# Two attention accumulators in place of one, and edges ranked by source with running counts along rows

### What does this kernel compute?

```python
def gat_layer(x, src, dst, W, al, ar, b):            # run twice, 8 heads of 32
    feat = (x @ W).reshape(N, HEADS, HEAD_DIM)
    el = jnp.sum(feat * al[None], axis=-1)
    er = jnp.sum(feat * ar[None], axis=-1)
    e = el[src] + er[dst]
    e = jnp.where(e > 0, e, NEG_SLOPE * e)
    m = jax.ops.segment_max(e, dst, num_segments=N)
    a = jnp.exp(e - m[dst])
    denom = jax.ops.segment_sum(a, dst, num_segments=N)
    msg = feat[src] * (a / denom[dst])[:, :, None]
    out = jax.ops.segment_sum(msg, dst, num_segments=N)
    return jax.nn.relu(out + b).reshape(N, HID_DIM)

x = x + gat(gat(layernorm(x)))
x = x + experts_0(layernorm(x))                      # top 2 of 8
x = x + mean_layer(layernorm(x))                     # mean of norm(x)[dst] summed by src, two 256x256 products
x = x + experts_1(layernorm(x))                      # top 2 of 16, with a layernorm at its end
```

### What does the change do?

The accumulator becomes two: items with an odd number are added into the second one, so an add waits only for the add two before it, save at a chunk's start, where both tiles are weighted in one instruction of twice the size. The second accumulator is zeroed by GpSimd for each layer, and at the layer's end the two are added in five pieces of five node tiles, which alternate with the products that make the hidden rows. The sort is built anew: ScalarE makes the membership of one bucket per step (25 steps, two activations over 391 columns, the second of which also counts), two small matrix products give each partition's starting places, and then VectorE scans one bucket per step along its 391 columns and multiplies by the membership, and TensorE adds the 25 results up in one PSUM bank. The one long scan and the passes over pieces of 500 values leave. The sort's final work moves from step 66 of the loop to step 58.

```diff
--- before.py
+++ after.py
@@ -163,10 +163,11 @@
     sel_item = arena.take(2, CI)
     sel_head = arena.take(H)
     bias_T = arena.take(K)
-    acc = arena.take(NT, ROW)
-    acc_flat = acc.rearrange("p a b -> p (a b)")
+    both = arena.take(2, NT * ROW)
+    acc_flat, spare_flat = both[:, 0, :], both[:, 1, :]
+    acc, spare = (a.rearrange("p (t c) -> p t c", t=NT) for a in (acc_flat, spare_flat))
     lane_keys = acc_flat[:, 0:NC * (P + 2)].rearrange("p (k c) -> p k c", k=NC)
-    gat_base, arena.used = arena.used, arena.used - NT * ROW + NC * (P + 2)
+    gat_base, arena.used = arena.used, arena.used - 2 * NT * ROW + NC * (P + 2)
     part_i = arena.take(2, dtype=I32)
     part_f = arena.take(2)
     lane_masks = arena.take(2, NC)
@@ -248,6 +249,7 @@
                allow_small_or_imprecise_dtypes=True).then_inc(pool_set, 1)
         g.iota(tile_no, [[1, ET]], base=0, channel_multiplier=0,
                allow_small_or_imprecise_dtypes=True).then_inc(pool_set, 1)
+        g.memset(spare_flat, 0.0).then_inc(pool_set, 1)
         g.wait_ge(rows_landed, 16 * 5)
         g.wait_ge(items_ready, EDGE_TILES)
         for c in range(NIC):
...
-    member_words = ceil_div(N_COL * NT, 2)
-    sort_member = x_flat[:, 0:member_words].bitcast(BF16)[:, 0:N_COL * NT].rearrange("p (a b) -> p a b", a=N_COL)
-    sort_work = x_flat[:, member_words:member_words + 1024].rearrange("p (a b) -> p a b", a=2)
-    sort_tile = x_flat[:, member_words + 1024:member_words + 1024 + N_COL]
-    sort_prefix = arena.take(N_COL * NT + 1)
-    sort_small = arena.take(4, NT)
+    COL_STEP = N_COL + N_COL % 2
+    member_words = NT * COL_STEP // 2
+    sort_member = x_flat[:, 0:member_words].bitcast(BF16).rearrange("p (b c) -> p b c", b=NT)[:, :, 0:N_COL]
+    sort_squares = x_flat[:, member_words:member_words + 2 * COL_STEP].rearrange("p (a c) -> p a c", a=2)[:, :, 0:N_COL]
+    sort_tile = x_flat[:, member_words + 2 * COL_STEP:member_words + 2 * COL_STEP + N_COL]
+    sort_run = arena.take(2, N_COL)
+    sort_zeros = sort_run.rearrange("p a c -> p (a c)")[:, 0:NI]
+    sort_tri = arena.take(P)
+    sort_count = arena.take(NT)
+    sort_small = arena.take(5, NT)
...
@@ -622,7 +624,7 @@
         for s in range(NG):
             if layer == 0 and s == 4:
                 sort_sync_begin(q)
-            if layer == 0 and s == 4 + 3 * SQ + 2:
+            if layer == 0 and s == 4 + 2 * NT + 7:
                 sort_sync_end(q)
                 q.wait_ge(sort_ready, SORT_PLACES)
                 weights_sync(q, 1)
@@ -636,6 +638,9 @@
     def gat_gpsimd(g_, layer):
         if layer == 0:
             g_.wait_ge(items_ready, ITEMS)
+        else:
+            g_.wait_ge(vo.sem, merged_step[0])
+            g_.memset(spare_flat, 0.0).then_inc(pool_set, 1)
         for j in range(NT - 3, NT):
             g_.wait_ge(table_landed[j % 3], table_value(layer, j))
         for s in range(NG):
...
@@ -689,6 +694,8 @@
                 ao.wait()
                 a.activation(sum_hot[:, at:at + n, :], sum_hot[:, at:at + n, :], ACT.Relu, bias=1.0,
                              scale=-1.0).then_inc(sum_hot_ready, 1)
+            if layer == 0:
+                sort_scalar(a, s - 4)
             k = chunk_at(s, 2)
             if k is not None:
                 n, at = chunk(k), (k * CI) % (RING * G)
...
@@ -866,8 +874,9 @@
             masks_vector(v)
             v.wait_ge(masks_ready, 3)
         vo.wait()
-        acc_zeroed = vo(v.memset(acc, 0.0))
-        vo.wait()
+        vo(v.memset(acc_flat, 0.0))
+        vo.wait()
+        v.wait_ge(pool_set, 7 + layer)
         for s in range(NG + LAG + 1):
             if layer == 0:
                 sort_vector(v, s - 4)
@@ -894,13 +903,24 @@
             if g >= 1:
                 add_vector(v, layer, g - 1, 2, G)
         v.wait_ge(acc_done, ii(layer, NI - 1))
-        heads = acc.rearrange("p t (h d) -> p t h d", h=H)
-        vo(v.tensor_scalar(r_den, heads[:, :, :, HD], 1e-30, None, ALU.max))
+        heads, others = (a.rearrange("p t (h d) -> p t h d", h=H) for a in (acc, spare))
+        vo(v.tensor_tensor(r_den, heads[:, :, :, HD], others[:, :, :, HD], ALU.add))
+        at = slice(0, MERGE * ROW)
+        vo.wait()
+        vo(v.tensor_tensor(acc_flat[:, at], acc_flat[:, at], spare_flat[:, at], ALU.add))
+        vo.wait()
+        vo(v.tensor_scalar(r_den, r_den, 1e-30, None, ALU.max))
         vo.wait()
         vo(v.reciprocal(r_den, r_den))
         vo.wait()
         for j in range(NT + 2):
+            if j < NT and j % MERGE == MERGE - 2 and j + 2 < NT:
+                at = slice((j + 2) * ROW, min(NT, j + 2 + MERGE) * ROW)
+                merged_step[layer] = merged_step[layer, j + 2] = vo(v.tensor_tensor(acc_flat[:, at], acc_flat[:, at],
+                                                                                    spare_flat[:, at], ALU.add))
             if j < NT:
+                if j and j % MERGE == 0:
+                    vo.wait(merged_step[layer, j])
                 hidden_step[layer, j] = vo(v.tensor_tensor(
...
@@ -946,19 +966,21 @@
             i = g * G + o
             r = v.snap(chunk_regs_v[i % CI], min_val=0, max_val=NT - 1)
             at = bass.ds(r * ROW, ROW)
-            if i:
-                v.wait_ge(acc_done, ii(layer, i - 1))
+            into = spare_flat if i % 2 else acc_flat
             if i and i % CI == 0:
                 z = layer * (NC - 1) + k
+                v.wait_ge(acc_done, ii(layer, i - 1))
                 v.wait_ge(seam_psum, z)
                 v.tensor_scalar(factors, bank[2][:, 300:300 + H], seam_at[:, 0, k:k + 1], seam_at[:, 1, k:k + 1],
                                 ALU.mult, ALU.add).then_inc(seam_taken, 1)
                 v.wait_ge(seam_taken, z)
-                rows = acc_flat[:, at].rearrange("p (h d) -> p h d", h=H)
-                vo(v.tensor_tensor(rows, rows, spread(factors, 2, HR), ALU.mult))
+                rows = both[:, :, at].rearrange("p a (h d) -> p a h d", h=H)
+                vo(v.tensor_tensor(rows, rows, spread(spread(factors, 1, 2), 3, HR), ALU.mult))
                 vo.wait()
+            elif i >= 2:
+                v.wait_ge(acc_done, ii(layer, i - 2))
             v.wait_ge(sums_psum, ii(layer, i))
-            v.tensor_tensor(acc_flat[:, at], acc_flat[:, at], bank[SUM_BANKS[i % 4]][:, 0:ROW],
+            v.tensor_tensor(into[:, at], into[:, at], bank[SUM_BANKS[i % 4]][:, 0:ROW],
                             ALU.add).then_inc(acc_done, 1)
 
     def scan_vector(v, layer, k):
...
@@ -1146,19 +1169,36 @@
         q.wait_ge(sorted_row_landed, 32)
         q.dma_start(sorted_tile_row, sorted_tile[0:NI].unsqueeze(0)).then_inc(sorted_row_landed, 16)
 
+    def sort_scalar(a, z):
+
+        if 1 <= z <= NT:
+            b = z - 1
+            if b == 0:
+                a.wait_ge(sort_ready, SORT_TILE)
+            ao.wait()
+            ao(a.activation(sort_squares[:, b % 2, :], sort_tile, ACT.Square, bias=iota[:, b:b + 1], scale=-1.0))
+            ao.wait()
+            a.activation(sort_member[:, b, :], sort_squares[:, b % 2, :], ACT.Relu, bias=1.0, scale=-1.0,
+                         accum_out=sort_count[:, b:b + 1]).then_inc(members_ready, 1)
+
     def sort_tensor(p, z):
-        if 1 + SQ <= z <= 2 * SQ:
-            if z == 1 + SQ:
-                p.wait_ge(sort_ready, SORT_MEMBERS)
-            bucket_product(p, by_source, z - 1 - SQ)
-        if 2 + 2 * SQ <= z <= 1 + 3 * SQ:
-            bucket_product(p, by_source, z - 2 - SQ)
+        if z == NT + 1:
+            p.wait_ge(members_ready, NT)
+            p.wait_ge(sort_ready, SORT_TILE)
+            p.matmul(bank[0][:, 0:NT], sort_tri, sort_count, start=True, stop=True)
+            p.matmul(bank[0][:, NT:2 * NT], ones, sort_count, start=True, stop=True).then_inc(bucket_psum, 1)
+        b = z - (NT + 4)
+        if 0 <= b < NT:
+            p.wait_ge(bucket_kept, b + 2)
+            p.matmul(bank[0][:, 0:N_COL], ident, sort_run[:, b % 2, :], start=(b == 0),
+                     stop=(b == NT - 1)).then_inc(bucket_psum, 1)
 
     def sort_vector(v, z):
         if z == 0:
-            v.memset(sort_prefix[:, 0:NI], 0.0).then_inc(sort_ready, 1)
+            v.memset(sort_zeros, 0.0).then_inc(sort_ready, 1)
             v.memset(sort_src[:, N_COL - 1:N_COL], 1 << 20).then_inc(sort_ready, 1)
             v.memset(sort_dst[:, N_COL - 1:N_COL], 0).then_inc(sort_ready, 1)
+            vo(v.tensor_scalar(sort_tri, iota, iota_item[:, 0:1], None, ALU.is_gt))
             v.wait_ge(sort_in_landed, 64)
             vo(v.tensor_scalar(sort_dst, sort_dst, 7, None, ALU.logical_shift_left))
             vo(v.tensor_scalar(sort_local, sort_src, P - 1, None, ALU.bitwise_and))
@@ -1170,27 +1210,49 @@
             vo(v.tensor_scalar(edge_value, edge_value, 1.0, None, ALU.add))
             vo(v.tensor_scalar(sort_src, sort_src, 7, None, ALU.arith_shift_right))
             vo.wait()
-            vo(v.tensor_copy(sort_tile, sort_src))
-        if 1 <= z <= SQ:
```

(84 more changed lines are left out.)

### What did one profiled run look like?

One profiled execution on the slowest core, in us unless ns is written; L12 is line 12 of the kernel. 1 busy time (PEld: TensorE's weight loads), 2 busy tenths in 40 slices (PEclk: granted clock), 3 DMA queues, 4 the chain that ended last, 5 costly groups with the idle time before them and its releaser, 6 DMA issues.

```text
span 3251.5 us, 39777 instructions
## 1 busy us (share of the span) xinstructions
PE 2194.7 (67%) x10648; PEld 1737.8 (53%) x10648; DVE 1835.6 (56%) x4254; ACT 1031.4 (32%) x2777; POOL 1954.1 (60%) x1924
## 2 busy tenths in 40 slices
PE   2477575777577777729999999605565556449970
PEld 1255343555355455428889999604444435449970
DVE  4688997887587777753322222255554444614437
ACT  0265343654466666503223333200000000103330
POOL 1477864770677777777766666237777774015337
PEclk9677666778678887758999999858987778559995
DMA  3455343552555555250031111145333333242224
GB/s 84 114 131 134 83 110 82 136 128 75 129 135 134 134 134 135 70 172 13 23 101 39 38 37 37 49 118 189 103 103 103 103 102 60 66 121 71 71 76 134
DMA packets 221541, 315.34 MB, mean 97 GB/s; under 512 B 73551, under 2 KB 167630, under 8 KB 221038
## 3 DMA queue, kind: packets, MB, share of 16 engines
q0 software_dynamic: 83088, 196.26, 23.6%
q1 hardware_dynamic: 137778, 116.14, 12.4%
q10 hardware_dynamic: 460, 0.40, 0.0%
HBM read 276.75 MB, written 36.29 MB: 96 GB/s over the span
## 4 chain that ended last, share of the span: by engine, by line
PE 32%; POOL 12%; issue 4%; DMA 4%; DVE 4%; SPq 2%; ACT 0%; DVEq 0%; POOLq 0%; ACTq 0%
PE bank L1573 10%; PE bank L1662 9%; POOL arena L1927 9%; POOL arena L1447 3%; PE bank L1630 3%; PE bank L1615 3%; PE bank L1986 2%; DMA arena<-norm_table,arena 2%; PE bank L1594 1%; PE bank L1548 1%; PE bank L1650 1%; PE bank L1953 1%; PE bank L1539 1%; SPq L1407 1%; SPq L1388 1%
## 5 line engine op out<-in xcount | busy, mean ns | idle before, releaser
L646 POOL DMA_INDIRECT arena<-table,arena x830 | 832.9, 1003 | 473.3 <-issue 233.0
L780 PE MATMUL bank<-arena 128*128 128x264 f32 x1660 | 645.1, 538 | 201.5 <-DVE arena L961 160.8
L780 PEld LDWEIGHTS bank<-arena 128*128 128x128 f32 x1660 | 386.8, 258 | 346.3 <-DVE arena L938 108.5
L1927 POOL DMA_INDIRECT arena<-norm_table,arena x415 | 406.4, 979 | 171.1 <-issue 119.7
L1199 POOL DMA_INDIRECT sorted_places<-edge_value,edge_place x391 | 391.0, 1000 | 121.6 <-issue 121.6
L961 DVE TENSOR_TENSOR arena<-arena,bank 128x264 f32 x830 | 354.7, 427 | 95.0 <-DVE arena L961 76.1
L1430 POOL DMA_INDIRECT arena<-token_rows,arena x120 | 165.7, 1381 | 392.3 <-PE bank L1650 229.9
L1986 PE MATMUL bank<-arena 128*128 128x258 f32 x830 | 278.0, 492 | 167.7 <-DMA arena<-norm_table,arena 165.0
L1573 PE MATMUL bank<-arena 128*128 128x128 f32 x2816 | 337.3, 277 | 0.2 <-DVE arena L1861 0.2
L1573 PEld LDWEIGHTS bank<-arena 128*128 128x128 f32 x2816 | 327.3, 193 | 0.7 <-issue 0.6
L2053 DVE TENSOR_TENSOR arena<-arena,bank 128x258 f32 x415 | 176.0, 424 | 268.5 <-PE bank L1986 237.0
(11 more groups left out here) (285 smaller groups left out, 3024.1 us busy)
## 6 DMA issues: line engine op xcount, KB each, us to landing
arena<-local_rows SPq DMA_DIRECT2D x206, 128.0 KB, 3.3
arena<-in_L_ffn_w SPq DMA_DIRECT2D x32, 512.0 KB, 7.8
expert_rows<-arena SPq DMA_DIRECT2D x120, 128.0 KB
arena<-table,arena POOLq DMA_INDIRECT x830, 3.0
arena<-in_L_ffn_W1p SPq DMA_DIRECT2D x8, 1024.0 KB, 15.9
arena<-in_L_ffn_W2p SPq DMA_DIRECT2D x8, 1024.0 KB, 12.0
arena<-norm_table,arena POOLq DMA_INDIRECT x415, 2.8
table<-arena SPq DMA_DIRECT2D x48, 132.0 KB, 2.6
```

The lines of the kernel that those rows point to most:

```text
L646: g_.indirect_dma_start(out=ring[:, c % (RING * G), :], out_offset=None, in_=tables[layer], in_offset=bass.IndirectOffsetOnAxis(ap=item_sr ...
L780: p.matmul(bank[SUM_BANKS[i % 4]][:, 0:ROW], sum_hot[:, (g % 3) * G + k, :], ring[:, i % (RING * G), :], start=True, stop=True).then_inc(s ...
L1927: g_.indirect_dma_start(out=g_ring[:, (g % 4) * G + k, 0:D], out_offset=None, in_=norm_table, in_offset=bass.IndirectOffsetOnAxis(ap=s_dst ...
```

### How long did it take before?

| | |
|---|---|
| time, median of 3 runs | 3253.0 us (3245.47 to 3255.09) |
| the profiled execution's own time | 3252.83 us |
| its span | 3251.5 us |
| busy: TensorE, VectorE, ScalarE, GpSimd | 2194.7, 1835.6, 1031.4, 1954.1 us |
| gathers of the first attention layer (L646) | from 113.8 us to about 728 us |
| gathers of the second attention layer (L646) | from about 822 us to 1342 us |
| lines of the sort on VectorE, busy | L1057 13.2, L1177 13.2, L1085 10.3, L1097 13.3, L1099 13.2 us |
| weighting of an accumulator tile at a chunk's start (L958) | 46 of 442 ns |
| zeroing of the accumulator (L869) | 2 of 5558 ns |

### What happened to the run time?

Change in run time: -2.3%.

| | before | after |
|---|---|---|
| time, median of 4 runs | 3252.5 us | 3177.8 us |
| lowest to highest | 3245.5 to 3255.1 us | 3173.9 to 3180.4 us |
| ratio, with its 95% interval | | 0.9773 (0.9758 to 0.9789) |
| span of the profiled execution | 3251.5 us | 3176.5 us |

The changed kernel is 2.3% faster, about 74.7 us by the medians. Where the time came from is read from the starts of the gathers, which mark the stages of the two attention layers. The last gather of the first layer is the one before the long pause between the layers. "Last add to x" is the start of the last instruction that adds the attention's result to `x`.

The account below looks back on a forecast made before the run. The prediction took GpSimd's gathers to pace the attention, except where the sort on VectorE held up the first layer: 3253 us, less 63 us recovered, plus 3 us added, gives 3193 us, between 3170 and 3218 us.

Parts of the forecast that it names:

- The place of the gain: First attention layer, 350 to 650 us: 64 gathers lost, 80 us, because the sort kept VectorE busy.
- the 0.7 us of room: VectorE's spare time in a 5 us step of the first layer's loop, set against 1.4 us of new sort work.
- its two parts: First layer's lost 80 us: the long scan's stop, some 32 us, and the 20 position steps, 48 us.
- The sort's term: First attention layer: the new sort recovers about 63 us of the 80 us lost.
- the remainder: First layer, 25 new sort steps: some 17 us of the 80 us stay lost.
- The term of the accumulators: Both attention layers: shorter add chain buys almost nothing in the second; merge, drain and doubled weighting together +3 us.
- the sum of what was "added": Layer ends: merge shows perhaps 4 us, less 2 to 3 us in the drain; doubled weighting mostly hidden; together +3 us.
- The ends of the layers: Each layer's end: merge about 7 us of VectorE, perhaps 4 us showing, less 2 to 3 us of drain waits.
- the case for slower: VectorE limits the 25 steps, only 32 us won back; merges, weightings, zeroing show 14 + 13 + 15 us: 3263 us; chance 0.03.

### Why was the prediction right, and where its sum was off?

The main cause of the 75 us is the new sort: with it alone, and a single accumulator as before, the kernel took 3190.8 us against 3251.7 us, 61 us less. The two accumulators bring the other 13 us (3190.8 to 3177.8 us), and both gains lie in the first attention layer. The forecast was 3193 us between 3170 and 3218 us, and faster; 3177.8 us was measured.

**The place of the gain was right, the cause only in part.** The prediction said that the first layer's gathers fell behind from 350 to 650 us because the sort kept VectorE busy: 64 gathers at 1.25 us, 80 us. After the change 10 of 240 gathers are missing instead of 64, and the layer's last gather starts 72.5 us earlier. The other stages moved by 4.2 us at most. But the 80 us have three parts in the trace of the kernel before. Two gathers held for 20.87 and 10.77 us beside the long scan and the long addition make 30 us. One wait of 21.46 us, at 545 us, makes 21 us. The rest, about 29 us, falls into the 20 position steps. In the wait of 21.46 us VectorE was not busy but idle for 14.2 us: SyncE stood at the sort's result, in the same step in which VectorE finishes it, and loaded no rows for ScalarE, which waited 21.66 us. The prediction did not see this, and charged each position step its full 2.4 us, without the 0.7 us of room that it gave to the new steps; so its two parts, 32 and 48 us, seemed to make up the 80 us. How much of the 61 us is owed to SyncE's part moving three steps behind VectorE's is not tested by a run.

**The sort's term came out right in size, with luck.** 63 us were forecast and 61 us measured. The loss of 80 us was a measured one, but the remainder was not derived rightly. A scan of 391 values took 1.02 us and not the estimated 0.8 us, since 2.1 ns a value leaves out a fixed part of about 0.2 us, and scan and product together 1.6 us; the prediction's own 0.8 and 0.5 us make 1.3 us and not its 1.4 us. With chained adds a step then took 6.31 us instead of 5.0, 1.3 us too long and not 0.7. Over 25 steps that is 33 us and not 17, of which 16 missing gathers, 20 us, show. The gathers run ahead of VectorE in the ring, and this lead, which the prediction put at nothing, seems to have taken up the difference; that it did is worked out from these figures and not tested.

**The term of the accumulators was mis-sized, and its sign was wrong.** The step that failed was the sum of what was "added": merge 4 us, less 2 to 3 us from shorter waits in the drain, doubled weighting hidden, together +3 us. Measured on top of the new sort it is -13 us; with the old sort it is about -19 us (ratio 0.9942, interval 0.9922 to 0.9962). Two things were overlooked.

- The gain of an add was read from the waits alone, 69.3 us over 759 adds, 0.09 us each. The trace shows chained adds 0.58 us apart and alternating ones 0.34 us apart: besides the wait of 0.15 us, the records of 0.42 us now overlap by about 0.08 us. The Trainium skill says in "Perfetto Trace Analysis", Optimizing Scalar/DVE Operations, that about half of the overhead in a profiled latency is write acknowledgement, which overlaps with the next instruction. The trace agrees that it overlaps, with four adds of 0.42 us in 1.45 us, and adds that a wait for the instruction before takes this away.
- That gain was weighed only where GpSimd sets the pace, in the second layer, and in the drains. There it buys as little as forecast: the second layer's gathers take 520.2 us before, 520.2 us with the new sort and chained adds, 521.4 us in the changed kernel. In the steps of the first layer in which the sort makes VectorE the limit, the gain was put at nothing without a reason. There it is 0.4 us a step: 5.91 us instead of 6.31 in the 25 steps of the new sort, 10 us in all, and with the old sort 4.98 instead of 5.36 us and 6.66 instead of 7.05 us in 20 steps each. With the new sort and chained adds the last gather of the first layer starts at 666.0 us, with alternating ones at 655.5 us.

**The ends of the layers were nearly right.** From the first layer's last gather to the reciprocal of the sums it is 51.2 us before and 46.0 us after, although two merging instructions now stand in it; from the reciprocal to the second layer's first gather 42.7 and 49.5 us. Together that is 1.6 us more. The second layer's end became 4.2 us shorter (67.8 to 63.6 us). A merging addition of five tiles took 1.53 us. GpSimd's zeroing took 5.6 us, where the case for slower had 15 us, and was done 30 us before the second layer's first gather.

**What stays lost is a matter of density.** The prediction let 17 us stay lost. About 12 us did (10 gathers). They lie in three waits of the gathers for the full ring, 3.9, 3.7 and 3.3 us at 440, 454 and 472 us, so behind the last scan at 427.9 us and around the sort's final work and SyncE's turn. By then VectorE's steps had been 0.9 us too long 25 times. With the same work laid into every second step the gathers run undisturbed through all of it, and the kernel takes 3167.3 us. With every scan doubled in its step, 26 us more of VectorE, the last gather comes 18.3 us later.

**The other way round did not come.** The case for slower had VectorE limiting the 25 steps and all additions showing, 3263 us. VectorE does limit them, but with 1.6 us a step instead of 2.4 us and shorter adds. In it, the long scan's stop was priced at "some 32 us", and the two held gathers make 30. The reason is not the one that the trace suggests, however. One gather of 20.87 us stood beside the scan of 20.52 us, as if one long instruction had held GpSimd. Cut into 25 pieces back to back, the scan let the gathers go on, and then GpSimd waited 28 us for the full ring; the kernel was 8.3 us slower, as VectorE was away 7.6 us longer. What costs is VectorE's absence from the loop.

### What carries over to other kernels?

When side work shares an in-order engine with a pipelined loop, count that engine's time step by step: side work is free up to the room in a step. Beyond it most of it shows (0.81 of 1.03 us a step here), once the lead of the other engines is used up. Thin slices in many steps beat both one long stop and thick slices in few. Look also at the in-order queue that waits for the side work's result: it should come to it some steps after the result is there, or the loop runs dry behind it. Weigh a saving on an engine in each stage by itself: the same shorter add was worth nothing where GpSimd set the pace and 0.4 us a step where the sort had made VectorE the limit. And price a chain of dependent instructions by the distance of their starts, counted over the gaps that really stand back to back, not by busy time or by waits alone.

### What did the runs show of the hardware that was not expected?

- A GpSimd gather that takes 0.95 us otherwise lasted 20.87 us beside a VectorE scan of 20.52 us with its operands in SBUF, and 10.77 us beside a VectorE addition of two SBUF tensors of 10.34 us. Beside back-to-back scans of 1.03 us every other gather lasted 1.65 us. The Trainium skill has, in "SBUF — State Buffer", SBUF: two separate sides, that a VectorE instruction with two SBUF inputs contends with a GpSimd instruction that reads SBUF, and that the loser is blocked for the whole instruction; the trace agrees with that. The Trainium skill also reports, in the same page's section Who interferes with whom, that `tensor_tensor` was not seen to stall a DMA; it infers that making the descriptors of a DMA issued by GpSimd needs only the write side. For these indirect gathers, whose indices lie in SBUF, the 10.77 us show the opposite.
- A scan in float32 costs 2.1 ns a value, 20.52 us for 9775 values, twice the 1.06 ns of the addition (10.34 us for as many), and the scan of 391 values 1.02 us, with bfloat16 inputs as with float32 ones (1.03 us).
- Two-input additions of 128x264 values in float32, one input in PSUM, start 0.34 us apart when each waits only for the one two before it, and 0.58 us apart when each waits for the one before.
